# Linear attention with expert routing: a state bank grown earlier, q and k in split precision, and a reordered tail

## The edit

- `grow_state(k, 0)`: four heads instead of three ahead of the second half of the attention, and the remaining three ahead of the rest features and of their wait, instead of behind them.
- `project_unit` for the last two groups of four chunks (units 8 to 15) runs in three passes on split operands. GpSimd splits the weights once (in pass 2 of the loop) and x once for each group (passes 2 and 6).
- In the main loop ScalarE does the gelu behind both halves of the squared scores.
- The tail: `route(g)` ahead of the second expert layer of f; the first layer of g ahead of the last unit of f's second layer, whose products go from VectorE to ScalarE; g's mixing weights are turned by themselves, ahead of its hidden rows; the last products go to `prod1` instead of `prod2`; the three matmuls on zeros in one row are gone and others stand elsewhere, on rows of x; the last output is made by VectorE.

```diff
@@ -146,11 +148,11 @@
         mv = sb("mv", [P, 2])
         table_probe, table_out = sb("table_probe", [P, 1]), sb("table_out", [P, 2 * NCH + 2])
         rs = sb("rs", [P, 1])
-        steady = sb("steady", [P, GRP])
 
         w1_hi, w1_lo, w2_hi, w2_lo = (sb(n, [D, NE * D], F32R) for n in ("w1_hi", "w1_lo", "w2_hi", "w2_lo"))
         x1_hi, x1_lo = (sb(f"x1T_{n}", [D, P], F32R) for n in ("hi", "lo"))
-        prod1, prod2 = sb("prod1", [P, NE // 2, D, 2]), sb("prod2", [P, NE // 2 + 1, D, 2])
+        prod1, prod2 = (sb(n, [P, NE // 2 + 1, D, 2]) for n in ("prod1", "prod2"))
+        steady = prod1[:].rearrange("p a d b -> p (a d b)")[:, 0:GRP]
         hsum, hh = sb("hsum", [P, D]), sb("hh", [P, D])
         hT_hi, hT_lo = sb("hT_hi", [P, P], F32R), sb("hT_lo", [P, P], F32R)
         cT = sb("cT", [NE, P])
...
             @block_.tensor
             def _(pe):
 
-                def keep_steady(dst, columns):
-
-                    nc.tensor.matmul(dst[:, 0:columns], steady[:, 0:P], steady[:, 0:columns], start=True, stop=True)
+                def keep_steady(dst, columns, rows=steady):
+
+                    nc.tensor.matmul(dst[:, 0:columns], rows[:, 0:P], rows[:, 0:columns], start=True, stop=True)
 
                 def project_unit(U, dst):
 
                     G, u = U // 4, U % 4
+                    if G >= G_PARTS:
+                        if U == 4 * G_PARTS:
+                            pe.wait_ge(wqk_ready, 2)
+                        if u == 0:
+                            pe.wait_ge(x_unit_ready, 2 * (G - G_PARTS + 1))
+                        in_parts(dst[:], wqk_hi[:, u], wqk_lo[:, u], xu_hi, xu_lo, slice(0, GRP)).then_inc(unit_done, 1)
+                        return
                     nc.tensor.matmul(dst[:], wqk_sb[:, u], xT_all[:, G * GRP:(G + 1) * GRP],
                                      start=True, stop=True).then_inc(unit_done, 1)
 
...
@@ -467,12 +482,27 @@
                     nc.tensor.transpose(FB[:, 2 * P:3 * P], hh[:], ident)
                     nc.tensor.transpose(FB[0:NE, 3 * P:4 * P], mix_all[:, c, 2, :], ident).then_inc(turned, 1)
 
+                def turn_last_mix():
+
+                    pe.wait_ge(mix_ready, LAST + 1)
+                    pe.wait_ge(b2_ready, LAST)
+                    nc.tensor.transpose(FB[0:NE, 3 * P:4 * P], mix_all[:, LAST, 2, :], ident).then_inc(last_mix_turned, 1)
+
+                def turn_last_hidden():
+
+                    pe.wait_ge(h_ready, LAST + 1)
+                    pe.wait_ge(b2_ready, LAST + 1)
+                    nc.tensor.transpose(FB[:, 2 * P:3 * P], hh[:], ident).then_inc(turned, 1)
+
                 def bias2(c):
 
                     if c == 0:
                         pe.wait_ge(in_b2, 16)
-                    pe.wait_ge(took, c + 1)
-                    pe.wait_ge(h_lo_ready, c + 1)
+                    if c < LAST:
+                        pe.wait_ge(took, c + 1)
+                        pe.wait_ge(h_lo_ready, c + 1)
+                    else:
+                        pe.wait_ge(last_mix_took, 1)
                     nc.tensor.matmul(FB[:, 0:D], cT[:], b2_sb[:], start=True, stop=True).then_inc(b2_done, 1)
 
                 def second(c, u):
...
@@ -495,7 +525,7 @@
                             project_rest(u, abcd[:, u])
                     query_features(n)
                     if k:
-                        grow_state(k, 0, range(0, 3))
+                        grow_state(k, 0, range(0, 4))
                     attend(k, 1)
                     if k == 0:
                         project_unit(4, bank[1])
@@ -508,6 +538,7 @@
                     if k == 0:
                         pe.wait_ge(in_routers, 16 * 3)
                         nc.tensor.matmul(FB[:, 0:NR * NE], pw_sb[:], uT_sb[:], start=True, stop=True).then_inc(rw_done, 1)
+                    grow_state(k, 0, range(4 if k else 0, HPB))
                     pe.wait_ge(yt_ready, 2 * k + 1)
                     if k:
                         pe.wait_ge(prod1_a, c + 1)
@@ -515,7 +546,6 @@
                     query_rest(n)
                     if k:
                         first(c, 1)
-                    grow_state(k, 0, range(3 if k else 0, HPB))
                     scores(n)
                     project_y(k)
                     if k == 0:
...
@@ -578,28 +608,27 @@
                 project_y(g)
                 pe.wait_ge(prod1_v, 2 * f + 2)
                 turn(f)
-                keep_steady(A, 512)
+                keep_steady(A, 512, xT_all)
                 turn_x1(g)
                 bias2(f)
+                route(g)
                 pe.wait_ge(prod1_a, f + 1)
                 second(f, 2)
-                route(g)
                 second(f, 1)
-                second(f, 0)
                 first(g, 2)
                 pe.wait_ge(yt_ready, 2 * g + 2)
                 first(g, 0)
                 first(g, 1)
-                pe.wait_ge(z_ready, g + 1)
-                for _ in range(3):
-                    keep_steady(A, 512)
-                pe.wait_ge(b2_ready, f + 1)
-                turn(g)
-                keep_steady(A, 512)
+                second(f, 0)
+                turn_last_mix()
+                keep_steady(A, 512, xT_all)
                 bias2(g)
-                pe.wait_ge(prod2_a, f + 1)
+                keep_steady(A, 512, xT_all)
+                turn_last_hidden()
+                keep_steady(A, 512, xT_all)
+                pe.wait_ge(prod2_a, f + 2)
                 second(g, 2)
-                pe.wait_ge(prod2_v, 2 * f + 2)
+                pe.wait_ge(prod2_v, 2 * f + 1)
                 second(g, 1)
                 pe.wait_ge(prod1_v, 2 * g + 2)
                 second(g, 0)
...
@@ -718,18 +747,26 @@
                     if c:
                         act.wait_ge(l2_done, NU * c)
                         act.wait_ge(b2_done, c)
-                    nc.scalar.activation(hT_hi[:], FB[:, 2 * P:3 * P], ACT.Copy)
-                    nc.scalar.activation(cT[:], FB[0:NE, 3 * P:4 * P], ACT.Copy).then_inc(took, 1)
-
-                def second_products(c):
-
-                    act.wait_ge(l2_done, second_count(c, 2))
+                    last = nc.scalar.activation(hT_hi[:], FB[:, 2 * P:3 * P], ACT.Copy)
+                    if c < LAST:
+                        last = nc.scalar.activation(cT[:], FB[0:NE, 3 * P:4 * P], ACT.Copy)
+                    last.then_inc(took, 1)
+
+                def take_last_mix():
+
+                    act.wait_ge(last_mix_turned, 1)
+                    act.wait_ge(b2_done, LAST)
+                    nc.scalar.activation(cT[:], FB[0:NE, 3 * P:4 * P], ACT.Copy).then_inc(last_mix_took, 1)
+
+                def second_products(c, u=2):
+
+                    act.wait_ge(l2_done, second_count(c, u))
                     if c:
-                        act.wait_ge(y_ready, c)
-                    src = SECOND_BANKS[c][2]
+                        act.wait_ge(y_ready, c if c < LAST else c - 1)
+                    src, prod = SECOND_BANKS[c][u], prod2 if c < LAST else prod1
                     for j in range(EU):
-                        last = nc.scalar.activation(prod2[:, EU + j // 2, :, j % 2], src[:, j * D:(j + 1) * D], ACT.Copy,
-                                                    scale=mix_all[:, c, 1, 2 * EU + j:2 * EU + j + 1])
+                        last = nc.scalar.activation(prod[:, 2 * u + j // 2, :, j % 2], src[:, j * D:(j + 1) * D], ACT.Copy,
+                                                    scale=mix_all[:, c, 1, u * EU + j:u * EU + j + 1])
                     last.then_inc(prod2_a, 1)
 
...
@@ -772,9 +809,9 @@
                         take_unit(4, bank[1])
                     take_state(k, 0)
                     score_squares(n, 0)
+                    score_squares(n, 1)
                     if k:
                         gelu(c)
-                    score_squares(n, 1)
                     if c >= 1:
                         output(c - 1)
                     if k:
@@ -824,18 +861,19 @@
                 take_turned_y(g, 1)
                 gelu(f)
                 take_hidden(f)
+                take_turned_x1(g)
                 load_table(ACT.Exp)
-                take_turned_x1(g)
                 routing_exp(g)
                 second_products(f)
+                first_products(g)
+                second_products(f, 0)
+                take_last_mix()
                 load_table(ACT.Gelu)
-                first_products(g)
                 gelu(g)
                 take_hidden(g)
                 output(f - 1)
                 second_products(g)
                 output(f)
-                output(g)
 
             @block_.vector
             def _(dve):
...
@@ -980,23 +1018,25 @@
                 def add_bias2(c):
 
                     dve.wait_ge(b2_done, c + 1)
-                    if c:
+                    if c and c < LAST:
                         dve.wait_ge(y_ready, c)
```

(72 more changed lines are left out.)

## The program it belongs to

```python
qf, kf = taylor_exp(q), taylor_exp(k)          # 1 + d + d*d features, d = 16
A = tril(qf @ kf.T);  y = A @ v                # per head
z = 1 / (sum(qf * cumsum(kf)) + EPS)
x = layernorm(x + (y * z) @ Wo)
C1, C2, C3 = three top-3 softmax routings of (x @ P_w.T) @ U.T
h = gelu(sum_e C1[:, e] * (x @ W1[e].T))
x = layernorm(x + sum_e C2[:, e] * (h @ W2[e].T) + C3 @ b2)
```

## The kernel as it stood

| | |
|---|---|
| time, median of 3 runs (lowest to highest) | 383.42 us (382.97 to 384.54) |
| time of the profiled execution | 382.92 us |
| its span | 381.1 us |
| TensorE (PE) busy | 359.5 us, 94% |
| VectorE (DVE) busy | 266.4 us, 70% |
| ScalarE (ACT) busy | 265.6 us, 70% |
| GpSimd (POOL) busy | 176.8 us, 46% |
| granted TensorE clock, mean | 0.994 |

### One profiled run, no edit

How to read it: one execution, slowest core, us unless ns; L and a number is a source line. 1 busy time by engine, 2 the same in 40 slices (tenths; PEclk the granted TensorE clock), 3 DMA queues, 4 the chain that set the end, 5 groups by cost and what they waited for, 6 DMA issues and landing times.

```text
span 381.1 us, 13559 instructions
## 1 busy us (share of the span) xinstructions
PE 359.5 (94%) x5653; PEld 280.7 (74%) x5653; DVE 266.4 (70%) x664; ACT 265.6 (70%) x533; POOL 176.8 (46%) x272
## 2 busy tenths in 40 slices
PE   7999999999999999999999999999999999999882
PEld 3566778778777877778787777878778878878651
DVE  3535487767768776786777677787767869775884
ACT  3685767877876776787777677767767876766552
POOL 2299533463725436272554627256462725411122
PEclk9999999999999999999999999999999999999997
DMA  7910000000000000000000000000000000000000
GB/s 244 272 53 2 3 2 4 9 2 3 9 2 9 3 9 2 3 9 3 9 3 3 10 2 9 2 10 3 3 8 3 9 2 9 3 9 2 2 0 22
DMA packets 5412, 7.30 MB, mean 19 GB/s; under 512 B 668, under 2 KB 4200, under 8 KB 5352
## 3 DMA queue, kind: packets, MB, share of 16 engines
q1 hardware_dynamic: 5208, 6.35, 5.4%
q10 hardware_dynamic: 144, 0.09, 0.1%
HBM read 5.39 MB, written 1.05 MB: 17 GB/s over the span
## 4 chain that ended last, share of the span: by engine, by line
PE 44%; POOL 21%; issue 18%; ACT 8%; DVE 8%; POOLq 0%; DVEq 0%; ACTq 0%
POOL kf L1157 13%; PE ef L438 7%; PE s L399 6%; ACT prod L704 4%; PE abcd L319 3%; PE ef L376 2%; PE abcd L305 2%; PE abcd L328 2%; PE ef L373 2%; PE ef L328 2%; ACT yT L672 2%; PE abcd L330 2%; PE abcd L329 2%; POOL x_lo L1128 1%; DVE x_all L999 1%
## 5 line engine op out<-in xcount | busy, mean ns | idle before, releaser
L1157 POOL TENSOR_TENSOR kf<-k 128x1088 f32<-128x1088 f32 x30 | 66.7, 2243 | 10.0 <-ACT k L746 10.0
L373 PE MATMUL ef<-st,qf 128*64 128x66 f32 x960 | 59.1, 224 | 2.3
L376 PE MATMUL ef<-v,at 128*64 128x66 f32 x1024 | 60.3, 222 | 0.2 <-issue 0.2
L373 PEld LDWEIGHTS ef<-st,qf 128*64 128x64 f32 x960 | 51.8, 137 | 5.5 <-issue 2.8
L376 PEld LDWEIGHTS ef<-v,at 128*64 128x64 f32 x1024 | 53.8, 137 | 1.3 <-issue 1.3
L642 ACT ACTIVATE qf<-abcd,cst 128x1024 f32<-128x1024 f32 x32 | 33.9, 1111 | 21.4 <-PE abcd L291 19.0
L877 DVE SCALAR_TENSOR_TENSOR at<-abcd,cst 128x1024 f32<-128x1024 f32 x32 | 39.1, 1224 | 9.3 <-ACT abcd L655 7.7
L693 ACT ACT_TABLE_LOAD x32 | 41.1, 1283 | 1.7 <-PEq L1286 1.2
L953 DVE TENSOR_TENSOR prod<-ef,mix_all 128x512 f32<-128x512 f32 x28 | 19.4, 692 | 31.2 <-PE ef L330 31.2
L655 ACT ACTIVATE abcd<-abcd,cst 128x1024 f32<-128x1024 f32 x32 | 34.5, 1082 | 6.5 <-PE abcd L319 4.7
L399 PEld LDWEIGHTS s<-v,kf 128*64 128x64 f32 x840 | 28.1, 137 | 12.6 <-issue 10.8
(11 more groups left out here) (195 smaller groups left out, 891.1 us busy)
## 6 DMA issues: line engine op xcount, KB each, us to landing
out<-x_all SPq DMA_DIRECT2D x16, 64.0 KB, 1.5
xT_all<-xT SPq DMA_DIRECT2D x1, 960.0 KB, 8.1
w_raw<-w1T SPq DMA_DIRECT2D x1, 768.0 KB, 4.4
w_raw<-w2T SPq DMA_DIRECT2D x1, 768.0 KB, 10.7
w_raw<-wkv SPq DMA_DIRECT2D x1, 640.0 KB, 5.8
wo_sb<-wo SPq DMA_DIRECT2D x1, 512.0 KB, 9.1
wqk_sb<-wqk SPq DMA_DIRECT2D x1, 256.0 KB, 3.0
cst<-consts SPq DMA_DIRECT2D x1, 128.0 KB, 3.9
```

The lines of the kernel that those rows point to most:

```text
L373: nc.tensor.matmul(ef[half, p, c:c + VW], qf[k % 2][:, h, half], st[:, h, :], start=first, stop=False, skip_group_check=True)
L376: mm = nc.tensor.matmul(ef[half, p, c:c + VW], at[:, h, half], v1[:, h, :], start=first and not k, stop=True, skip_group_check=True)
L1157: nc.gpsimd.tensor_tensor(out4, here, ahead, ALU.mult).then_inc(kp_ready, 1)
```

## Expected

TensorE, busy 94% of the span, was taken to bound the main loop. Terms of 2.8 us (wait), 1.6 (units) and 1.6 (tail) sum to 6.0, so 377.4 us, a gain of 1.6%; range 374.5 to 381.5.

## Measured

Faster: a run takes 1.6% less time than it did.

The changed kernel takes 377.48 us (median of four, 377.21 to 377.77) against 383.51 us: a ratio of 0.984 with an interval of 0.9817 to 0.9862. The profiled execution took 377.63 us, its span 375.7.

A forecast was written before the change was run, and what follows sets the result against it.

The forecast's parts named there:

- TensorE bounds the loop: Main loop: TensorE is busy 94% of the span and its idle time in the loop is small.
- filling its wait for the turned y: Ahead of the rest features: three heads' matmuls, about 0.45 us, fill some 0.2 us a pass, giving 2.8 of 3.3 us.
- The expert layer's three passes: Between rest features and scores: three passes at 0.23 us each still cover most of ScalarE's 0.69 us of squares.
- Units 8 to 15 of q and k: Each unit falls from about 0.9 us on TensorE to 0.69; eight give 1.6 us, with GpSimd splitting operands beside this.
- The gelu behind both squares: Main loop: costs nothing; squares take 2.16 us, TensorE has 3.0 us of work before turning the hidden rows.
- The tail gives 1.6 us: After the loop: VectorE and ScalarE set the stretch; one product moved to ScalarE and a shorter last output give 1.6 us.
- The strongest way to a slower kernel: Later gelu and rest features' squares each cost TensorE 0.4 us in 14 passes, 11.2 us: 388.6 us; chance of slower 0.05.

## Review

### Why the prediction was right

The largest part of the measured gain is a small wait of TensorE that recurred in every pass of the loop and is now filled with work that stood ready: with the first state bank's order alone put back the kernel took 380.17 us instead of 377.48, 2.7 us of the 6.0. The shorter tail is next, 1.9 us by the profiles; put alone into the kernel before, it gained 2.6 us by time (383.75 and 381.13), and the 0.7 beyond its length are not explained. The later gelu gives 1.3 us and the units in three passes 1.0, each measured with that part put back alone.

With 1.9 for the tail these come to 6.9, more than 6.0. The bank's order and the gelu act on the same wait in passes 10 to 14 (a pass is one turn of the main loop, counted from 0), so part of it is counted twice: there the later gelu is worth 0.33 us a pass with the new order (21.85 us without it, 21.52 with it) but only 0.05 to 0.12 with the old one (21.68 and 21.75 in the two kernels without it, 21.63 in the one with it). By the two profiles passes 1 to 14 gained 5.4 us and the tail 1.9, and of these 7.3 the start and pass 0 took back 1.9.

The prediction's sum was 2.8 us for the wait, 1.6 for the units and 1.6 for the tail. That it came out at 6.0 to the tenth is luck in part: a gain that it put at nothing (the gelu) and a larger tail stand against units that gave less and a start and a pass 0 that took longer.

- *TensorE bounds the loop, and filling its wait for the turned y, 3.3 us in all, gives 2.8.* The mechanism was right, and the size as well (2.7), but by errors that cancel. Each of passes 2 to 9 gains 0.35 us rather than 0.25 from the order, since the fourth head also fills a wait of up to 0.2 us for y ahead of the second half of the attention, which only the weight loads' rows show. Against that, pass 0 loses 1.0 us, which the prediction missed: there the whole bank used to stand behind the rest features and cover ScalarE's squares of them; it now stands ahead, no expert layer stands in its place, and the scores wait 0.93 us. Passes 10 to 14 keep only 0.1 to 0.15 us each: the moved matmuls also stood between the expert layer and `grow_delta`, the last addition to the state, and without them TensorE comes to `grow_delta` 0.21 us before VectorE has masked the scores, whose bank it writes.
- *The expert layer's three passes, 0.23 us each, still cover most of the 0.69 us of squares of the rest features.* Right in the loop: about 0.1 us a pass stays uncovered, where the step from the last of these passes to the scores takes 0.43 us, against 0.32 to the bank's matmuls that followed before. It was wrong in pass 0.
- *Units 8 to 15 of q and k, made in passes 2 to 9, give 1.6 us, and GpSimd splits the operands beside it.* The mechanism was right and the term a little large: 1.2 us by the passes, 1.0 by the time. A unit went from 0.95 to 0.78 us, not to 0.69: three passes follow one another at 0.23 us, and the step to the next, differently shaped matmuls costs 0.09 more. The Trainium skill, on the page "FP8 and Floating Point Precision", section "TensorE Precision Notes", says that true FP32 takes four passes through the array. The trace is close to that: the plain unit's 0.95 us, the step to the next matmuls included, is 4.1 times the 0.23 us of one pass. GpSimd's six splits, 0.6 to 1.3 us each, put no wait on TensorE's list.
- *The gelu behind both squares costs nothing.* It does more than that: it gives 1.3 us. The prediction looked at who waits for the gelu (the turn of the hidden rows, which had slack) and not at what the gelu, itself waiting for VectorE's sum, held up: the second square, and through it the second mask and `grow_delta`. With the gelu put back between the squares it waited 0.47 us in pass 11, and TensorE's wait ahead of `grow_delta` was 0.53 us instead of 0.21. The gain is all in passes 10 to 14, where no unit of q and k covers the wait. With the gelu left in its old place, the new bank order would have made these passes slower, 21.85 us against 21.68 before; with both they are at 21.52.
- *The tail gives 1.6 us, by one product moved to ScalarE and a shorter last output.* It gives 1.9, and gives it also alone, on the old loop, but these two are at most about half of it. By the time since the last turn of x1, 0.5 us were won by the turn of the last chunk's hidden rows (8.85 us before, 8.38 after): VectorE's sum of the hidden products starts 1.2 us earlier (6.65 and 5.46), but ScalarE's table load then holds up the gelu. Another 0.6 are won from there to the start of the last second layer (10.57 and 9.49), since the turn of the mixing weights and their bias product now stand ahead of the hidden rows. The last sum brings 0.3 more (13.98 and 12.58), since the statistics of chunk f no longer stand between VectorE's last two products, and the remaining 0.5 lie behind that sum, where VectorE now writes the last output and GpSimd has one step less.
- *The strongest way to a slower kernel, 0.4 us lost to each of two waits (for the later gelu, and for the rest features' squares) in every pass,* did not come about: TensorE's list shows no wait for the gelu in the loop, and the squares cost about 0.1 us a pass and 0.93 in pass 0.

The start of the profiled execution, up to the first rest features, took 1.0 us longer than before (10.91 and 9.94 us). It was 10.77 and 10.83 us in the profiles of the two other kernels with the new bank order and 10.40 and 10.43 in the two with the old one. Most of the difference lies in the first eight matmuls of q and k (1.05 us before, 1.92 after, 1.43 with the bank's order put back). With one profile of each kernel, what part the change has in it stays open.

### What to carry to other kernels

When one engine is busy for 94% of the span, look for its smallest waits that recur in every pass, in the rows of its weight loads too, and fill them with work whose inputs are long there; before moving a block, ask what it was covering where it stood, in the first pass and in passes with less work as well. An instruction that waits for another engine, placed in the middle of a queue, holds up all behind it: judge a move by what stops waiting, not only by who waits for the thing moved. A gain that comes out at the size forecast can still be made of other parts than forecast; only putting the parts back one by one shows it.

### What was not expected of the hardware

In the profiled execution of the kernel with the bank's order put back, TensorE's granted clock fell in the tail. By stretches of 3 and 2 us (start and end, length, busy time and count of PE, PEld, DVE, ACT and POOL, then the granted clock, the DMA share and GB/s):

```profile
357.00:360.00 3.00, 1.66 (x7) 0.61 (x6) 2.79 (x7) 0.73 (x3) 0.76 (x2) 1.00 0.00 0
360.00:362.00 2.00, 2.00 (x9) 1.57 (x9) 1.33 (x11) 1.81 (x3) 0.71 (x2) 0.69 0.00 0
362.00:364.00 2.00, 2.00 (x6) 1.61 (x5) 0.68 (x4) 1.43 (x7) 0.57 (x2) 0.50 0.02 4
364.00:366.00 2.00, 2.00 (x10) 1.57 (x10) 1.47 (x6) 1.14 (x4) 1.08 (x4) 0.95 0.00 0
```

0.50 is the lower level, 1.2 GHz, and a matmul record of 512 columns took 0.63 us there instead of 0.39. TensorE had been busy for 1.66 of the 3 us up to 360 and was fully busy from there on, through the fall and the rise. The changed kernel, with the same tail, was granted 1.00 throughout its own tail up to the last matmul, though TensorE was busy for 1.65 us of the same 3 us of it (354.56 to 357.56) and fully busy for the next 2 us; so was the kernel before with the new tail, with 1.66 us. What set the fallen execution apart stays open. The fall made this tail 1.6 us longer (20.0 and 18.4 us): the nine expert passes in it, 360.66 to 364.39, took 3.73 us against 2.17 in the changed kernel (358.22 to 360.39). With it this execution was the slowest of the four of its kernel, 381.49 us against a median of 380.17.
